# Second aggregation of a graph network: the second eight row tiles in two passes of four

## What was changed

The first eight row tiles are made as before. The second eight are made in two passes of four: a unit of loads and splits holds two contraction tiles of four row tiles (still 128 x 1024), eight units to a pass. The loops over units on SP, PE, ACT and DVE for this half are written out. Each unit is loaded by eight transfers of `adj` and one of the kept copy, where there were four and one, and added in two instructions, where there was one. z tiles 8 to 11 are taken out after the first of the two passes, 12 to 15 after the second. The splits of z tiles 0 to 7 move among the last four units, those of 8 to 11 come before the last pass ends, and `first_raw(1)`, which needs z tiles 8 to 11 alone, moves to before the splits of the two plain row tiles.

```diff
--- before.py
+++ after.py
@@ -53,6 +53,8 @@
 
     adj_half = adj.rearrange("(r k a) (q h m) -> h r k a q m", r=G, a=B, q=G, h=2)
     kept_half = adj_t_blocks.rearrange("(h t) p (k m) -> h k p t m", h=2, m=P)
+    adj_quarter = adj.rearrange("(r k a) (q e m) -> e r k a q m", r=G, a=B, q=G, e=4)
+    kept_quarter = adj_t_blocks.rearrange("(e t) p (j n) -> e j p t n", e=4, n=2 * P)
 
     ctx = ExitStack()
     with ctx:
@@ -113,6 +115,12 @@
 
 
         w_raw, w_hi, w_lo = nat[:, 1, :], blk_hi[:, 1, :], blk_lo[:, 1, :]
+
+        def quarter_freed(u):
+
+            if u % H == H - 1:
+                return s_acc, NT + H + G * (u // H + 1)
+            return s_unit, NT + u - u // H
 
         def unit(t, s):
 
@@ -299,9 +307,20 @@
             with sp.Fori(1, NT // S) as i:
                 for s in range(S):
                     reload_unit(0, S * i + s, s)
-            with sp.Fori(0, NT // S) as i:
-                for s in range(S):
-                    reload_unit(1, S * i + s, s)
+            def load_quarter(u, s):
+
+                e, j = u // H, u % H
+                for k in range(2):
+                    n = slice(k * G * P, (k + 1) * G * P)
+                    for q in range(G):
+                        sp.dma_start(unit(nat, s)[group(q), n].rearrange("a (q m) -> a q m", q=G),
+                                     adj_quarter[2 + e, q, 2 * j + k, :, :, :]).then_inc(s_natu[s], 16)
+                sp.dma_start(unit(tr, s).rearrange("p (t n) -> p t n", t=G), kept_quarter[2 + e, j, :, :, :])                  .then_inc(s_tru[s], 16)
+
+            for u in range(NT):
+                sp.wait_ge(s_sym, NT + u - S + 1)
+                sp.wait_ge(s_blo, SPLIT2 + NT + u - S + 1)
+                load_quarter(u, u % S)
 
             def load_kept(v, par):
                 sp.dma_start(tr[:, par, :], adj_t_blocks[v, :, :]).then_inc(s_tr[par], 16)
@@ -563,17 +582,34 @@
                 if (FIRST + i) % 8 == 1:
                     pe.wait_ge(s_x1, NT)
 
-            def free_second(i):
-                pe.wait_ge(s_z, i + 1)
-
-            for half, bank_free in ((0, free_first), (1, free_second)):
-                unit_products(half, 0, 0, bank_free=bank_free)
-                with pe.Fori(0, NT // S - 1) as i:
-                    for s in range(S):
-                        unit_products(half, S * i + s + 1, (s + 1) % S)
-                unit_products(half, NT - 3, 1)
-                unit_products(half, NT - 2, 2)
-                unit_products(half, NT - 1, 3, done=s_acc)
+            unit_products(0, 0, 0, bank_free=free_first)
+            with pe.Fori(0, NT // S - 1) as i:
+                for s in range(S):
+                    unit_products(0, S * i + s + 1, (s + 1) % S)
+            unit_products(0, NT - 3, 1)
+            unit_products(0, NT - 2, 2)
+            unit_products(0, NT - 1, 3, done=s_acc)
+
+            def quarter_products(u):
+
+                s, e, j = u % S, u // H, u % H
+                pe.wait_ge(s_bhi, SPLIT2 + NT + u + 1)
+                pe.wait_ge(s_blo, SPLIT2 + NT + u + 1)
+                for k in range(2):
+                    first, last = j == 0 and k == 0, j == H - 1 and k == 1
+                    for i in range(G):
+                        if first:
+                            pe.wait_ge(s_z, G * e + i + 1)
+                        m = slice((2 * i + k) * P, (2 * i + k + 1) * P)
+                        ins = product(acc[:, (FIRST + G * e + i) % 8, :], (unit(blk_hi, s)[:, m], unit(blk_lo, s)[:, m]),
+                                      act_tile(2 * j + k), first, last)
+                        if last:
+                            ins.then_inc(s_acc, 1)
+                if j < H - 1:
+                    ins.then_inc(s_unit, 1)
+
+            for u in range(NT):
+                quarter_products(u)
 
 
             pe.wait_ge(s_z, H + 1)
@@ -768,10 +804,10 @@
             for t in range(H):
                 take_z(t, FIRST + t)
             split_unit(NT + S - 1, S - 1, (s_acc, NT + H))
-            with act.Fori(1, NT // S) as i:
-                for s in range(S):
-
-                    split_unit(NT + S * i + s, s, (s_unit, NT + S * i + s - S))
+            for u in range(S, NT - S):
+                split_unit(NT + u, u % S, quarter_freed(u - S))
+            for t in range(H, H + G):
+                take_z(t, FIRST + t - H)
 
 
             def split_z(k):
@@ -783,22 +819,24 @@
                 act.wait_ge(*used)
                 nc.scalar.copy(blk_hi[:, par, :], tr[:, par, :]).then_inc(s_bhi, 1)
 
-            with act.Fori(0, H) as k:
-                act.wait_ge(s_unit, NT + k)
-                split_z(k)
-
             def split_t(name, g, raws):
                 act.wait_ge(s_traw, raws)
                 nc.scalar.copy(form(name, g)[0], raw_form(name, g)).then_inc(s_thi, 1)
 
+            for j in range(G):
+                u = NT - S + j
+                split_unit(NT + u, u % S, quarter_freed(u - S))
+                split_z(2 * j)
+                split_z(2 * j + 1)
             split_t("T2", 0, 2)
             split_t("T3", 0, 3)
             split_t("T4", 0, 4)
-            split_kept(0, 0, 1, (s_unit, 2 * NT - 3))
-            for k in range(H, NT):
+            for k in range(H, H + G):
+                act.wait_ge(*quarter_freed(H + k // 2))
+                split_z(k)
+            split_kept(0, 0, 1, quarter_freed(NT - 3))
+            for k in range(H + G, NT):
                 take_z(k, FIRST + k - H)
-                if k < NT - 1:
-                    act.wait_ge(s_unit, NT + k)
                 split_z(k)
             split_kept(1, 1, 1, (s_acc, TILE3))
 
@@ -1100,10 +1138,33 @@
             units(0, 1, True)
             with dve.Fori(H // S, NT // S) as i:
                 units(0, i, False)
-            with dve.Fori(0, H // S) as i:
-                units(1, i, False)
-            with dve.Fori(H // S, NT // S) as i:
-                units(1, i, True)
+            def symmetric_quarter(u):
+
+                s, e, j = u % S, u // H, u % H
+                dve.wait_ge(s_natu[s], 16 * G * (NT // S) + 32 * G * (u // S + 1))
+                dve.wait_ge(s_tru[s], 16 * (NT // S) + 16 * (u // S + 1))
+                for k in range(2):
+                    half_unit = slice(k * G * P, (k + 1) * G * P)
+                    blocks = unit(tr, s).rearrange("p (t k q b) -> p k t q b", k=2, q=G, b=B)[:, k, :, :, :]
+                    other = unit(nat, s)[:, half_unit].rearrange("p (q t b) -> p t q b", q=G, b=B)
+                    ins = nc.vector.tensor_tensor(blocks, blocks, other, ALU.add)
+                diag = 2 * j - H - G * e
+                if not 0 <= diag < G:
+                    ins.then_inc(s_sym, 1)
+                else:
+                    ins.then_inc(s_sadd, 1)
+
+                    dve.wait_ge(s_sadd, H + 2 * e + diag // 2 + 1)
+                    for k in range(2):
+                        m = 2 * (diag + k) + k
+                        own = unit(tr, s)[:, m * P:(m + 1) * P]
+                        ins = nc.vector.tensor_tensor(own, own, ident2[:, :], ALU.add)
+                    ins.then_inc(s_sym, 1)
+
+            symmetric_quarter(0)
+            for u in range(NT - S):
+                symmetric_quarter(u + 1)
+                split_unit(NT + u, u % S)
 
 
             def split_z(k):
@@ -1140,8 +1201,12 @@
                 hi, lo = form(name, g)
                 nc.vector.tensor_tensor(lo, raw_form(name, g), hi.bitcast(fp32), ALU.subtract).then_inc(s_tlo, 1)
 
-            with dve.Fori(0, H) as k:
-                split_z(k)
+            for u in range(NT - S, NT):
+                if u + 1 < NT:
+                    symmetric_quarter(u + 1)
+                split_unit(NT + u, u % S)
+                for k in range(2 * (u - NT + S), 2 * (u - NT + S) + 2):
+                    split_z(k)
             first_raw(0)
             second_raw(0, 1)
             third_raw(0)
@@ -1149,8 +1214,11 @@
             split_t("T2", 0, 1)
             split_t("T3", 0, 2)
             split_t("T4", 0, 3)
+            for k in range(H, H + G):
+                split_z(k)
+            first_raw(1)
             split_tile(SPLIT3, 0)
-            with dve.Fori(H, NT) as k:
+            for k in range(H + G, NT):
                 split_z(k)
             split_tile(SPLIT3 + 1, 1)
 
@@ -1238,7 +1306,6 @@
                 nc.vector.tensor_tensor(upper(q, 1), upper(q, 1), product_of(q, "N3"), ALU.add).then_inc(s_taken, 1)
 
             n += 4
-            first_raw(1)
             second_raw(1, 5)
             fourth_raw(1, 6)
             take_out(0, FIRST)
```

## The computation

```python
# x: 2048 x 512, adj: 2048 x 2048, weight: 512 x 512, all float32
h = relu(layernorm(x))
x = x + (adj @ (h @ weight) + bias)              # first aggregation
h = relu(layernorm(x))
s = 0.5 * (adj + adj.T) + I
deg = s.sum(axis=1); dinv = deg ** -0.5
L = dinv[:, None] * s * dinv[None, :]
x = x + adj @ (L @ h)                            # second aggregation (z = L @ h), then the third
```

## The kernel as it stood

| what | value |
|---|---|
| time, median of 3 runs (lowest, highest) | 578.19 us (578.02, 578.63) |
| the profiled execution: time, span | 578.03 us, 576.2 us |
| PE busy | 568.8 us, 99% |
| weight loads (PEld) | 494.7 us, 86% |
| DVE busy | 390.1 us, 68% |
| ACT busy | 285.4 us, 50% |
| PE, DVE, ACT busy, 390 to 420 us | 30.00, 23.71, 18.31 of 30 |
| the same, 420 to 450 us | 30.00, 28.92, 14.04 of 30 |
| the same, 450 to 500 us | 48.55, 43.62, 19.63 of 50 |
| granted PE clock in all these stretches | 1.00 |

### Its profile

The page is one execution under the profiler, slowest core; times in us unless marked ns, Lnnn a source line. Parts: engine busy times, 40 slices in busy tenths (PEclk is TensorE's granted clock), DMA queues, the critical chain, the costliest instruction groups (busy, mean ns, idle before and its releaser), DMA issues. The chain is left out here.

```text
span 576.2 us, 9553 instructions
## 1 busy us (share of the span) xinstructions
PE 568.8 (99%) x3092; PEld 494.7 (86%) x3092; DVE 390.1 (68%) x507; ACT 285.4 (50%) x861; POOL 53.9 (9%) x58
## 2 busy tenths in 40 slices
PE   8999999999999999999999999999999899999997
PEld 6887888888888888888888888888889899999997
DVE  6888647565565546975644435539599998779772
ACT  4577797677677673433232422135826333333330
POOL 0333411113113111000000000000000000000000
PEclk9999999999999999999999999999999999999999
DMA  7997989756757557799966766622225444442411
GB/s 231 243 204 150 245 248 292 201 163 217 198 164 219 145 180 185 191 231 242 221 200 175 208 188 196 192 73 73 74 91 165 125 150 130 147 146 79 144 38 36
DMA packets 79679, 97.94 MB, mean 170 GB/s; under 512 B 6176, under 2 KB 55328, under 8 KB 77344
## 3 DMA queue, kind: packets, MB, share of 16 engines
q1 hardware_dynamic: 77056, 92.95, 57.8%
q0 software_dynamic: 2304, 4.20, 4.3%
q10 hardware_dynamic: 288, 0.39, 0.2%
HBM read 76.55 MB, written 20.97 MB: 169 GB/s over the span
## 5 line engine op out<-in xcount | busy, mean ns | idle before, releaser
L407 PE MATMUL acc<-act_hi,blk_hi 128*128 128x512 f32 (+2 forms) x768 | 275.2, 358 | 0.5 <-DVE blk_lo L906 0.5
L409 PE MATMUL acc<-act_hi,blk_lo 128*128 128x512 f32 (+2 forms) x768 | 275.0, 358 | 0.0
L408 PE MATMUL acc<-act_lo,blk_hi 128*128 128x512 f32 (+2 forms) x768 | 275.0, 358 | 0.0
L906 DVE TENSOR_TENSOR blk_lo<-tr,blk_hi 128x1024 fp32r<-128x1024 f32 (+2 forms) x79 | 114.3, 1448 | 79.4 <-ACT blk_hi L726 60.3
L407 PEld LDWEIGHTS acc<-act_hi,blk_hi 128*128 128x128 f32 x768 | 145.1, 189 | 21.7 <-issue 0.7
L409 PEld LDWEIGHTS acc<-act_hi,blk_lo 128*128 128x128 f32 x768 | 145.1, 189 | 21.4
L408 PEld LDWEIGHTS acc<-act_lo,blk_hi 128*128 128x128 f32 x768 | 145.1, 189 | 21.2
L643 ACT ACTIVATE blk_hi<-tr 128x128 fp32r<-128x128 f32 x256 | 75.3, 296 | 39.2 <-issue 18.7
L726 ACT CAST blk_hi<-tr 128x1024 fp32r<-128x1024 f32 x32 | 33.7, 1052 | 111.6 <-PE acc L409 101.8
L817 ACT CAST blk_hi<-tr 128x1024 fp32r<-128x1024 f32 x29 | 30.3, 1051 | 46.3 <-PE acc L409 37.3
L643 ACT ACTIVATION_READ_ACCUMULATOR blk_hi<-tr 128x1 f32 x256 | 48.0, 187 | 0.0
(11 more groups left out here) (115 smaller groups left out, 584.1 us busy)
## 6 DMA issues: line engine op xcount, KB each, us to landing
tr<-adj_t_blocks SPq DMA_DIRECT2D x50, 512.0 KB, 4.5
nat<-in_adj_dram SPq DMA_DIRECT2D x64, 256.0 KB, 5.8
adj_t_blocks<-tr SPq DMA_DIRECT2D x16, 1024.0 KB, 3.9
nat<-in_adj_dram SPq DMA_DIRECT2D x128, 128.0 KB, 3.0
late<-adj_t_blocks SPq DMA_DIRECT2D x10, 512.0 KB, 5.1
res<-in_L_gnn_bias_dram POOLq DMA_DIRECT2D x16, 256.0 KB, 10.2
out_dram<-res SPq DMA_DIRECT2D x62, 64.0 KB, 3.0
res<-in_x_dram SPq DMA_DIRECT2D x8, 256.0 KB, 7.4
```

Source lines behind the costliest of these rows:

```text
L407: nc.tensor.matmul(dst, w[0], a[0], start=first, stop=False)
L408: nc.tensor.matmul(dst, w[0], a[1], start=False, stop=False)
L409: return nc.tensor.matmul(dst, w[1], a[0], start=False, stop=last)
L906: nc.vector.tensor_tensor(lo, raw, hi.bitcast(fp32), ALU.subtract).then_inc(s_blo, 1)
```

## Forecast, written ahead of the run

PE was taken to bound the kernel; of 3.5 us of earlier DVE work, capped by its wait at `take_n5`, about 1.2 us stays: 578.2 - 1.2 = 577.0 us, 8 times in 10 between 576.3 and 578.2 us.

## Timing with the edit

The edit hardly moved the run time (-0.21%).

The changed kernel took 577.27 us (median of 20 runs, 576.58 to 578.57); the kernel before took 578.44 us beside it (20 runs, 578.02 to 579.40). The ratio is 0.9979, with a 95% interval of 0.9972 to 0.9986: faster by about 1.2 us.

A forecast was written before the change was run, and what follows sets the result against it.

The forecast's parts named there:

- nothing could be won or lost in the second aggregation itself: PE in the second aggregation: matmuls keep number, shape and order and run without a wait, so no change there.
- with four z tiles left instead of eight ACT would end them 2.3 us earlier: ACT's z tiles at the end: four left, first taken near 406.3 us, ending near 411.5 instead of 413.84 us.
- DVE must wait for PE at `take_n5`: Start of the third aggregation: the fifth product ends at about 444.4 us, limiting DVE's gain to about 1.2 to 1.4 us.
- The last wait: PE's second gap in the third aggregation, 453.48 to 454.70 us, losing 1.10 us: predicted to keep about half a microsecond.
- two shifts: Before DVE's crowded stretch: ACT's z tiles end some 2.3 us earlier and 1.22 us of `first_raw(1)` leaves, 3.5 us together.
- The way to a slower kernel: Second aggregation: transfers and written-out loops cost a guessed 0.1 us per unit, about 579.5 us; slower by over 0.2%: 0.11.

## Review

### Why the prediction was right, and where its account was short

The main cause: PE is busy all the time that the change touches, and it loses time only at two products shortly afterwards, where it waits for DVE to finish the low half of an operand. Before, these two waits cost 1.76 us; with the change 0.42 us is left, because DVE comes earlier to the part, some 418 to 454 us in the trace of before, where it works nearly back to back. Between the same two matmuls, one at the start and the last one, PE took 558.56 us before and 557.15 us after (PE's stretch), and the median time fell from 578.44 to 577.27 us. With the new passes, transfers and written-out loops kept, but the z tiles and `first_raw(1)` as late as before, both waits were back (1.60 us) and the time was 578.66 us beside 578.97 us for the kernel before, a ratio of 0.9999 by all runs.

The forecast was 577.0 us, between 576.3 and 578.2 us, as a gain of 1.2 us; measured were 577.27 us and a gain of 1.17 us. Point by point:

- That nothing could be won or lost in the second aggregation itself was right. PE is busy for all of 250 to 420 us in both traces (170.00 of 170 us), and without the waits for DVE PE's stretch is 556.80 us before and 556.73 us after.
- That with four z tiles left instead of eight ACT would end them 2.3 us earlier was right in kind; it was 2.62 us, by the start of the operand split that follows. The first of the four was taken where it was expected, but a pair of take and split took 1.24 us, where before it took 1.30 us with one more wait between the two (below).
- That DVE must wait for PE at `take_n5` (it takes the fifth product of the first pair out of its bank) and that this caps the gain was right, and carried the number. DVE waited 0.88 us there, and with that instruction moved behind the next split no wait for a split was left and the stretch fell by another 0.45 us. The last wait was put at about half a microsecond; it was 0.42 us.
- That two shifts share in the gain (fewer z tiles at the end, and `first_raw(1)`, an instruction of 1.22 us on DVE, out of the way) is the step that was not thought through. They were added to 3.5 us and then capped, which gives the right number, but either alone reaches the cap or nearly. With `first_raw(1)` put back where it was, the stretch was 557.17 us, as with the whole change, since its 1.22 us only filled a wait of 1.32 us for PE at `take_out`, where DVE adds a finished row tile to the result. With `first_raw(1)` moved alone, in the kernel before, the stretch was 557.33 us and the time 577.14 us (ratio 0.9976): the new passes are not needed for this gain. The account named one wait for PE on DVE's way; there were three, of 1.32, 0.62 and 0.88 us, and the first alone swallowed what the second shift gave.
- The way to a slower kernel, nine transfers per unit and written-out loops that delay a unit, had more to it than was granted, and its sum is off: 0.1 us for each of 16 units on top of 578.2 us is 579.8 us, not 579.5 us. SP took 5.98 us to issue a unit, on average, and PE 5.44 us to use one (below), and DVE's idle time for loads rose from 5.7 to 39.8 us between 250 and 385 us. It reached no product: the low half of the last unit was ready at 391.01 us, and PE came to that unit at about 404 us (120 matmuls of 0.2267 us before 431.16 us, when it began the half-size products).

The Trainium skill, page "Perfetto Trace Analysis", section "Optimization Strategy", says to find the gaps on the engine in question, see which wait blocks it, and make what it waits for start sooner or end faster; this case's trace agrees, two gaps of 1.76 us in all shrinking to one of 0.42 us by an earlier start on DVE.

### What to carry to other kernels

When an engine that is nearly always busy waits at a few places, follow the chain of the engine that it waits for back to where that one idles. Work that can move into the idle time is worth what it takes off the chain, but only up to the next point at which the chain waits for something else, so count those points before adding two gains. For differences of 1 us, compare two traces between two matmuls that both have, and not by their spans: here the start alone differed by 1.3 us.

### What the runs showed of the hardware

Here a transfer of half the size cost its issuing engine as much. The view of the instructions of one tile on SP's queue, for the loads of `adj` from 250 to 385 us (durations of one issue in ns, least, median, most). Before, 128 KB each:

```profile
L280 SPq DMA_DIRECT2D nat<-in_adj_dram x94: 563/564/1336, 249.8 to 369.6; - x94
```

After, the 64 KB ones:

```profile
L316 SPq DMA_DIRECT2D nat<-in_adj_dram x128: 560/598/1252, 286.9 to 381.1; - x128
```

Size is not all that matters: the load of the kept copy, 512 KB in both kernels, took 0.44 us to issue before and 0.59 us after; which difference between the two does that was not tried. The timeline of SP's queue, after, for two units:

```profile
334.45 5.05 SPq L316 DMA_DIRECT2D nat<-in_adj_dram  x8
339.54 0.59 SPq L318 DMA_DIRECT2D tr<-adj_t_blocks  x1
340.23 5.66 SPq L316 DMA_DIRECT2D nat<-in_adj_dram  x8
345.93 0.59 SPq L318 DMA_DIRECT2D tr<-adj_t_blocks  x1
346.62 3.77 SPq L316 DMA_DIRECT2D nat<-in_adj_dram  x6
```

A unit's issues took 5.78 and 6.39 us, and the sixteen units began 5.98 us apart on average (286.92 to 376.65 us); PE uses a unit in 24 matmuls, 5.44 us at the 0.2267 us between starts in this part. Over 16 units the lead of the four buffers was enough for that; how many more it would have carried was not tried. In the kernel before the five issues of a unit took about 3.5 us. The Trainium skill, page "DMA: Bandwidth & Descriptors", section "Issuing engines are not separate DMA queues", calls the time to initiate a transfer usually small relative to the transfer itself; the trace agrees for one transfer, 0.60 us against a median of 2.6 us from issue to landing of 64 KB, but with nine in a row on one engine the issue set the pace of the loads.

One more wait on ACT cost about 0.06 us, although what it waits for was already done. In the kernel before ACT waits between take and split of a z tile for the unit that last read the place it writes to (`act.wait_ge(s_unit, NT + k)`), in all of the last eight pairs but the eighth. PE had begun the last unit at 402.64 us, before the first of these pairs, so the units waited for were done. The pairs came every 1.30 us, and the eighth took 1.24 us, as do all pairs of the changed kernel, which has no such wait there (407.56, 408.81, 410.05 us). The timeline of ACT, before, for the last two pairs and the instruction behind them:

```profile
411.30 0.68 ACT L762 ACTIVATE nxt<-acc,half_dinv 128x512 f32<-128x512 f32 x1
412.07 0.62 ACT L779 CAST act_hi<-nxt 128x512 fp32r<-128x512 f32 x1
412.60 0.68 ACT L762 ACTIVATE nxt<-acc,half_dinv 128x512 f32<-128x512 f32 x1
413.31 0.62 ACT L779 CAST act_hi<-nxt 128x512 fp32r<-128x512 f32 x1
413.84 1.91 ACT L784 CAST blk_hi<-tr 128x2048 fp32r<-128x2048 f32 x1
```

No run changed that wait alone.

The start scatters. PE's last wait of the start ended between 14.17 and 15.48 us in the seven traces, in a part that no edit changed. With one trace of each kernel some of this could belong to the kernels, but the times of the kernel before alone, 20 runs from 578.02 to 579.40 us, spread over as much.
